# A post-norm attention and MoE layer: slot table by one-hot matmuls, routing positions for all tokens at once, x1 normalised by ScalarE, output projection in fp32

## The chip, the cores and the metric

The kernel runs on one core of a Trainium2 chip. The metric is its time on the device in microseconds, the median of three runs.

## The reference

The layer has 4 x 512 tokens of width 256, 16 attention heads of 16, and 16 experts with a hidden width of 512, of which each token uses two.

```python
x = hidden                                                   # [4, 512, 256]
qkv = einsum('bsh,oh->bso', x, w_qkv)                        # causal softmax attention over 16 heads
x = layernorm(x + einsum('bsh,oh->bso', attn, w_o))          # x1 in the kernel
logits = x @ router_w                                        # [2048, 16]
top_vals, top_ids = top_k(logits, 2)
probs = softmax(top_vals)                                    # the gates
for e in range(16):
    out += combine[:, e:e + 1] * (silu(x @ W1[e]) @ W2[e])   # only for the tokens whose top two hold e
x = layernorm(x + out)
```

## The kernel before

Attention comes first, in 16 groups of four heads; the expert weights are split into a high and a low bf16 part meanwhile. Then four token groups of 512 tokens (b = 0 to 3) go through the output projection, the residual, the first layernorm (x1), the router, the top two and the gates. Each token's two (token, expert) pairs get a position in a table with room for 128-row tiles of each expert, and 32 indirect DMAs of GpSimd store the token numbers at these positions in DRAM. When all have landed, one indirect DMA reads back the 48 rows in use, TensorE transposes them, and VectorE makes of them the gather and scatter indices. The 47 expert tiles follow: GpSimd gathers the rows of x1, TensorE goes through W1 and W2 of the tile's expert, whose number it has loaded into a register, and GpSimd scatters the results. A last stage adds the two gated results to x1 and normalises. TensorE takes its instructions in the order of the program, with project_out(b + 2) behind the router of b, and VectorE takes residual(b + 1) ahead of the routing of b and behind x1 of b.

Of the kernel before, what the change touches and what calls it, by code (L numbers as in the profile page):

```python
# [14 lines left out]
P = 128  # L15
B, S, H = 4, 512, 256
NH, HD = 16, 16
T = B * S
# [5 lines left out]
TOPK = 2  # L24
MOE_TILES = (TOPK * T + E * (P - 1)) // P
SLOT_TILES = T // P + 1
# [73 lines left out]
def post_norm_moe_layer(nc, x, xT, wqkvT, woT, router, W1, W2, out):  # L100
    ctx = ExitStack()
    with ctx:
# [3 lines left out]
        def sem(name):  # L106
# [6 lines left out]
        slot_scr = nc.dram_tensor("slot_scr", [E * SLOT_TILES * P, 1], I32, kind="Internal").ap()  # L113
# [12 lines left out]
        wo = sb("wo", [P, 2, KC, H], BF16)  # L126
# [19 lines left out]
        wo_f = wstg[:, 1536:2048].rearrange("p (c n) -> p c n", c=KC)  # L146
# [11 lines left out]
        aT = hold_v[:, 0:1024].bitcast(BF16).rearrange("p (a c n) -> p a c n", a=2, c=KC)  # L158
        r1 = hold_v[:, 2048:3072].rearrange("p (i n) -> p i n", i=QT)
# [20 lines left out]
        mv = sb("mv", [P, QT, 2], F32)  # L180
        ve = sb("ve", [P, QT], F32)
        rstd = sb("rstd", [P, QT], F32)
        warm = sb("warm", [P, 1], F32)
        mhalf = sb("mhalf", [P, QT], F32)
        lg = sb("lg", [P, QT, E], F32)
        top = sb("top", [P, QT, 8], F32)
        topi = sb("topi", [P, QT, 8], U32)
        topf = sb("topf", [P, QT, 2], F32)
        hot = hold_q[:, 1024:1536].rearrange("p (t k e) -> p t k e", t=TT, k=TOPK)
        anyb = sb("anyb", [P, QT, E], BF16)  # L190
        excl = sb("excl", [P, QT, E], BF16)
        total = sb("total", [P, E], BF16)
        pree = sb("pree", [P, QT, E], F32)
        prod = hold_q[:, 1536:2048].rearrange("p (t k e) -> p t k e", t=TT, k=TOPK)
        posf = sb("posf", [P, TT, TOPK], F32)
        posu = sb("posu", [P, TT, TOPK], U32)
        gate = sb("gate", [P, TT, TOPK], F32)
        gtmp = sb("gtmp", [P, 2, QT], F32)
        e_i = sb("e_i", [P, E], I32)
        e_f = sb("e_f", [P, E], F32)  # L200
        eoff = sb("eoff", [P, E], F32)
        e128 = sb("e128", [P, E], F32)
        j_i = sb("j_i", [P, MOE_TILES + 1], I32)
        j_f = sb("j_f", [P, MOE_TILES + 1], F32)
        tok = sb("tok", [P, TT, TOPK], I32)
        pcol_i = sb("pcol_i", [P, 1], I32)
        pcol = sb("pcol", [P, 1], F32)
        empty_i = sb("empty_i", [P, E * SLOT_TILES], I32)
        ones_f = sb("ones_f", [P, E], F32)
        cnt = sb("cnt", [P, E], F32)  # L210
        nt = sb("nt", [P, E], F32)
        binc = sb("binc", [P, E], F32)
        spare = sb("spare", [P, MOE_TILES + 1], F32)
        big = hold_v[:, 3072:3072 + (MOE_TILES + 1) * E]
        ef = sb("ef", [P, MOE_TILES + 1], F32)
        ei = sb("ei", [P, MOE_TILES + 3], I32)
        lep = sb("lep", [P, E], F32)
        used = sb("used", [P, E], F32)
        colf = sb("colf", [P, 4], F32)
        ei_tmp = sb("ei_tmp", [P, MOE_TILES + 1], U32)  # L220
        rowu = sb("rowu", [P, 1], U32)
        slots = hold_v[:, 3840:3968].bitcast(I32)
        slotf = hold_v[:, 3968:4096]
        gidx = sb("gidx", [P, MOE_TILES + 1], U32)
        yidx = sb("yidx", [P, MOE_TILES + 1], U32)
# [10 lines left out]
        empty_out = sem("empty_out")  # L236
# [10 lines left out]
        wch_hi, wch_lo, late_lo = sem("wch_hi"), sem("wch_lo"), sem("late_lo")  # L247
        aT_rdy, aT_hi, aT_lo, op_rdy, res_done, ln_step = (sem("aT_rdy"), sem("aT_hi"), sem("aT_lo"),
                                                           sem("op_rdy"), sem("res_done"), sem("ln_step"))
        var_rdy, rstd_rdy, x1_rdy, x1_hi, x1_lo, x1_out = (sem("var_rdy"), sem("rstd_rdy"), sem("x1_rdy"),  # L250
                                                           sem("x1_hi"), sem("x1_lo"), sem("x1_out"))
        x1T_rdy, x1T_cp, lg_rdy, rt = sem("x1T_rdy"), sem("x1T_cp"), sem("lg_rdy"), sem("rt")
        any_rdy, pre_rdy, pos_rdy, gexp_in, gexp, gate_done = (sem("any_rdy"), sem("pre_rdy"), sem("pos_rdy"),
                                                               sem("gexp_in"), sem("gexp"), sem("gate_done"))
        scat = sem("scat")
        cnt_rdy, plan, row_rdy, slot_in, slotT_in, slotT, gidx_rdy, ei_rdy = (
            sem("cnt_rdy"), sem("plan"), sem("row_rdy"), sem("slot_in"), sem("slotT_in"), sem("slotT"),
            sem("gidx_rdy"), sem("ei_rdy"))
# [45 lines left out]
        def _(sp):  # L304
# [9 lines left out]
            sp.dma_start(wo_f, woT.rearrange("(c p) n -> p c n", p=P)).then_inc(ld_w[1], 16)  # L314
# [3 lines left out]
            sp.wait_ge(cst, 1)  # L318
            sp.dma_start(slot_scr.rearrange("(p n) o -> p (n o)", p=P), empty_i[:, :]).then_inc(empty_out, 16)

# [34 lines left out]
            sp.wait_ge(w_lo, 2)  # L355
            load_stack(0)
            load_stack(1)
            sp.wait_ge(cst, 17)
# [22 lines left out]
            def late_fetch(n):  # L381
                if n < W_SLOTS:
                    sp.wait_ge(wch_lo, 2 * (A_CHUNKS - W_SLOTS + n + 1))
                else:
                    m = n - W_SLOTS
                    if m % 2 == 0:
                        sp.wait_ge(wch_lo, A_HALVES + m // 2 + 1)
                    else:
                        sp.wait_ge(late_lo, m // 2 + 1)
                src, stage, _ = w2_views(E // 2 + n, n % W_SLOTS)  # L390
                sp.dma_start(stage, src).then_inc(wch_in[n % W_SLOTS], 16)
# [36 lines left out]
        def _(pool):  # L428
# [7 lines left out]
            made(pool.memset(empty_i[:, :], TOPK * T))  # L436
# [11 lines left out]
            made(pool.iota(j_i[:, :], [[1, MOE_TILES + 1]], base=0, channel_multiplier=0))  # L448
            made(pool.iota(tok[:, :, :], [[TOPK * P, TT], [1, TOPK]], base=0, channel_multiplier=TOPK))
            made(pool.iota(pcol_i[:, :], [[1, 1]], base=0, channel_multiplier=1))  # L450
            made(pool.memset(mhalf[:, :], -0.5))
            made(pool.memset(total[:, :], 0.0))
# [27 lines left out]
            def norm_factor(b):  # L480
                pool.wait_ge(var_rdy, b + 1)
                pool.tensor_tensor(rstd[:, :], ve[:, :], mhalf[:, :], ALU.pow).then_inc(rstd_rdy, 1)

            def place_tokens(b):
                pool.wait_ge(pos_rdy, b + 1)
                for i in range(QT):
                    for k in range(TOPK):
                        t = QT * b + i
                        pool.indirect_dma_start(slot_scr, bass.IndirectOffsetOnAxis(ap=posu[:, t, k:k + 1], axis=0),  # L489
                                                tok[:, t, k:k + 1], None).then_inc(scat, 16)  # L490

            pool.wait_ge(empty_out, 16)
# [7 lines left out]
            pool.wait_ge(row_rdy, 1)  # L500
            pool.wait_ge(scat, 16 * TT * TOPK)
            pool.indirect_dma_start(slots[0:MOE_TILES + 1, :], None, slot_scr.rearrange("(r n) o -> r (n o)", n=P),
                                    bass.IndirectOffsetOnAxis(ap=rowu[0:MOE_TILES + 1, 0:1], axis=0)).then_inc(slot_in, 16)
            pool.wait_ge(gidx_rdy, 1)
            pool.wait_ge(yidx_rdy, 1)
# [9 lines left out]
            def scatter(j):  # L515
                pool.wait_ge(y_cp, j + 1)
                pool.indirect_dma_start(y_scr, bass.IndirectOffsetOnAxis(ap=yidx[:, j:j + 1], axis=0),  # L517
                                        ysb[:, j % 2, :], None).then_inc(y_out[j % 2], 16)
# [16 lines left out]
        def _(act):  # L535
            act.wait_ge(ld_w[0], 16)
            act.copy(wqkv[:, 0, :, :], wqkv_f).then_inc(w_hi, 1)
            for b in range(B):
                if b == 1:
                    act.wait_ge(ld_w[1], 16)  # L540
                    act.copy(wo[:, 0, :, :], wo_f).then_inc(w_hi, 1)
# [58 lines left out]
            def attention_high(b):  # L600
                for c in range(KC):
                    act.wait_ge(aT_rdy, KC * b + c + 1)
                    act.wait_ge(op_rdy, 2 * b)
                    act.copy(aT[:, 0, c, :], ps[:, c, :]).then_inc(aT_hi, 1)

            attention_high(0)
            attention_high(1)
            for b in range(B):
                act.wait_ge(x1_rdy, QT * (b + 1))
                if b > 0:  # L610
                    act.wait_ge(x1_out, 16 * b)
                act.copy(x1hl[:, :, 0:H], x1[:, QT * b:QT * (b + 1), :]).then_inc(x1_hi, 1)
# [3 lines left out]
                if b + 2 < B:  # L616
                    attention_high(b + 2)
                act.wait_ge(gexp_in, b + 1)
                act.activation(gtmp[:, 1, :], gtmp[:, 0, :], ACT.Exp).then_inc(gexp, 1)
                for n in (2 * b, 2 * b + 1):  # L620
# [3 lines left out]
                    act.copy(high, stage).then_inc(wch_hi, 1)  # L624

# [52 lines left out]
        def _(dve):  # L678
            dve.wait_ge(w_hi, 1)
            dve.tensor_tensor(wqkv[:, 1, :, :], wqkv_f, wqkv[:, 0, :, :], ALU.subtract).then_inc(w_lo, 1)  # L680
            for b in range(B):
                if b == 1:
                    dve.wait_ge(w_hi, 2)
                    dve.tensor_tensor(wo[:, 1, :, :], wo_f, wo[:, 0, :, :], ALU.subtract).then_inc(w_lo, 1)
# [3 lines left out]
            dve.wait_ge(cst, 15)  # L688
# [3 lines left out]
            dve.wait_ge(cst_v, 3)  # L692
            dve.tensor_scalar(eoff[:, :], e_f[:, :], float(SLOT_TILES * P), None, ALU.mult).then_inc(cst_v, 1)
            dve.tensor_scalar(e128[:, :], e_f[:, :], float(P), None, ALU.mult).then_inc(cst_v, 1)
            dve.scalar_tensor_tensor(spare[:, :], j_f[:, :], float(P), pcol[:, 0:1].to_broadcast([P, MOE_TILES + 1]),
                                     ALU.mult, ALU.add).then_inc(cst_v, 1)
            with dve.Fori(0, B) as b:
# [52 lines left out]
            def attention_low(b):  # L750
                for c in range(KC):
                    dve.wait_ge(aT_hi, KC * b + c + 1)
                    dve.tensor_tensor(aT[:, 1, c, :], ps[:, c, :], aT[:, 0, c, :], ALU.subtract).then_inc(aT_lo, 1)

            def residual(b):
                dve.wait_ge(ld_x1[b % 2], 16 * (b // 2 + 1))
# [22 lines left out]
            for b in range(B):  # L779
# [10 lines left out]
                if b + 2 < B:  # L790
                    attention_low(b + 2)
# [437 lines left out]
```

## Time and profile before

| | |
|---|---|
| median of 3 runs | 496.68 us (496.29 to 497.96) |
| the profiled execution | 496.33 us |
| its span | 493.9 us |
| busy PE, DVE, ACT, POOL | 365.9, 270.8, 218.5, 253.0 us |
| 8 subtractions of 128x1024 for the weights' low parts in the middle stage | 4 on GpSimd, 2.1 us each; 4 on VectorE, 1.2 us each |
| ScalarE's copy of 128x1024 (x1 to bf16) | 1.05 us |
| fp32 transposes, 8 of 128 columns | 1.04 us at a granted clock of 1.0, 1.97 us at 0.5 |
| router matmuls, 16 in fp32 | 1.96 us or 3.59 us, likewise |

PE is TensorE, DVE is VectorE, ACT is ScalarE, POOL is GpSimd. The span is what the profiler saw from the first to the last instruction; the time includes launch and end. From 260 to 310 us, the end of the middle stage, TensorE is busy for about 10 us and its granted clock is 0.50, the lower level of 1.2 GHz; in the expert tiles it is 1.00.

### The profile page before, as it was taken

Reading aid. Unit: us, or ns where it says so; the run is one execution under the profiler, and the core shown is the slowest. Engines: PE = TensorE matmul, PEld = TensorE weight load, DVE = VectorE, ACT = ScalarE, POOL = GpSimd, SP = SyncE. Lnnn points to the kernel's source line nnn. Section 1 sums busy time; section 2 is a strip of 40 time slices with the busy share of each in tenths; the row PEclk is TensorE's granted clock in tenths of the full one; section 3 lists DMA queues with packets and bytes.
Section 4 is the critical chain, followed back from the end, with each engine's and each line's share of the span. In section 5 each row is a group of like instructions: output and inputs, shape, how many; then the busy total and the mean of one; then the engine's idle time right before and its main releaser. Section 6 shows DMA issues by size and latency. Waiting matters only on the chain. (4 is left out here: it accounts for less than half of the span.)

```text
span 493.9 us, 9913 instructions
## 1 busy us (share of the span) xinstructions
PE 365.9 (74%) x3586; PEld 261.2 (53%) x3586; DVE 270.8 (55%) x630; ACT 218.5 (44%) x368; POOL 253.0 (51%) x303
## 2 busy tenths in 40 slices
PE   2996799999999999767443400899996899998000
PEld 0563254455455455346432400899996799997000
DVE  2633756787787787138997570334433234332394
ACT  2642056777777777923332400233332133333145
POOL 3000055666666676712677864566665366664050
PEclk9999559999999999998785555799999799999655
DMA  8799504545646543352463200223322123321815
GB/s 279 249 336 266 124 27 111 166 130 133 168 129 142 160 132 88 99 158 85 129 107 82 69 0 23 76 86 98 97 88 86 44 86 98 96 78 54 281 70 170
DMA packets 47729, 60.51 MB, mean 123 GB/s; under 512 B 6138, under 2 KB 37258, under 8 KB 47690
## 3 DMA queue, kind: packets, MB, share of 16 engines
q1 hardware_dynamic: 42122, 47.58, 33.5%
q0 software_dynamic: 5568, 12.37, 8.6%
q8 instruction: 29, 0.48, 0.4%
q14 instruction: 10, 0.08, 0.1%
HBM read 40.80 MB, written 18.90 MB: 121 GB/s over the span
## 5 line engine op out<-in xcount | busy, mean ns | idle before, releaser
L708 DVE TENSOR_REDUCE m<-ps 128x1 f32<-128x512 f32 (+3 forms) x176 | 102.8, 634 | 44.8 <-PE ps L985 44.7
L461 POOL TENSOR_SCALAR_AFFINE_SELECT w<-w 128x256 f32<-128x256 f32 x64 | 26.0, 406 | 101.8 <-ACT w L581 101.8
L1167 PE MATMUL ps<-w,wqkv 128*128 x564 | 70.5, 276 | 5.5 <-issue 5.4
L581 ACT ACTIVATE w<-ps 128x1024 f32<-128x1024 f32 (+1 forms) x64 | 58.5, 916 | 35.6 <-PE ps L1003 35.6
L883 DVE TENSOR_TENSOR wqkv<-wqkv 128x512 bf16<-128x512 f32 x47 | 32.5, 692 | 74.3 <-ACT wqkv L631 74.3
L1154 PE MATMUL ps<-hold_q,w 128*128 128x128 bf16 x1128 | 72.7, 222 | 0.1
L982 PE MATMUL ps<-w,hold_q 66*128 66x512 bf16 (+3 forms) x256 | 65.9, 328 | 7.7 <-DMA hold_q<-maskb 4.7
L1154 PEld LDWEIGHTS ps<-hold_q,w 128*128 x1128 | 67.0, 100 | 0.4 <-DVE hold_q L879 0.4
L511 POOL DMA_INDIRECT hold_v<-x_scr,gidx x47 | 45.1, 960 | 41.6 <-PE ps L1142 36.2
L631 ACT ACTIVATE wqkv<-ps 128x512 f32<-128x512 f32 x47 | 28.1, 598 | 82.7 <-PE ps L1154 82.7
L1167 PEld LDWEIGHTS ps<-w,wqkv 128*128 128x128 bf16 x564 | 53.7, 99 | 11.8 <-issue 5.6
L517 POOL DMA_INDIRECT y_scr<-hold_q,yidx x47 | 47.2, 1005 | 21.9 <-issue 12.5
L467 POOL TENSOR_TENSOR w<-hold_w,w 128x512 bf16<-128x512 f32 x48 | 55.4, 1155 | 1.9
L1003 PE MATMUL ps<-hold_q,w 68*128 68x512 bf16 (+3 forms) x256 | 52.9, 313 | 4.2 <-DMA hold_q<-mrow 3.3
L985 PE MATMUL ps<-maskb,identb 128*128 128x128 bf16 (+2 forms) x176 | 46.2, 263 | 0.0
L489 POOL DMA_INDIRECT slot_scr<-tok,posu x32 | 35.8, 1118 | 17.0 <-issue 8.5
L982 PEld LDWEIGHTS ps<-w,hold_q 66*128 66x128 bf16 x256 | 24.4, 103 | 37.1 <-DVE m L708 17.0
L637 ACT COPY hold_q<-ps 128x256 f32<-128x256 f32 x47 | 17.5, 372 | 43.4 <-PE ps L1167 41.8
L879 DVE COPY hold_q<-ps 128x512 bf16<-128x512 bf16 x47 | 19.9, 424 | 23.2 <-PE ps L1142 23.2
L1003 PEld LDWEIGHTS ps<-hold_q,w 68*128 68x128 bf16 x256 | 21.4, 101 | 21.3 <-issue 10.9
L938 PE MATMUL ps<-w,wqkv 128*128 (+1 forms) x96 | 23.3, 403 | 9.7 <-DVE w L687 9.7
L1017 PE MATMUL ps<-w,hold_v 128*32 128x512 f32 (+1 forms) x256 | 30.1, 591 | 0.0
(143 smaller groups left out, 500.9 us busy)
## 6 DMA issues: line engine op xcount, KB each, us to landing
hold_w<-W_dram SPq DMA_DIRECT2D x32, 512.0 KB, 5.1
q_scr<-w SPq DMA_DIRECT2D x16, 256.0 KB, 3.1
k_scr<-w SPq DMA_DIRECT2D x16, 256.0 KB, 3.3
hold_q<-q_scr SPq DMA_DIRECT2D x16, 256.0 KB, 3.8
w<-k_scr SPq DMA_DIRECT2D x16, 256.0 KB, 4.6
w<-y_scr SPq DMA_DIRECT2D x4, 1024.0 KB, 9.1
ax<-xT_dram SPq DMA_DIRECT2D x4, 512.0 KB, 7.5
x_scr<-hold_q SPq DMA_DIRECT2D x4, 512.0 KB, 5.0
```

What stands on the lines that cost most here:

```text
L467: pool.tensor_tensor(low, stage, high, ALU.subtract).then_inc(wch_lo, 1)
L489: pool.indirect_dma_start(slot_scr, bass.IndirectOffsetOnAxis(ap=posu[:, t, k:k + 1], axis=0), tok[:, t, k:k + 1], None).then_inc(scat, 16)
L511: pool.indirect_dma_start(xg[:, j % XRING, :], None, x1_scr, bass.IndirectOffsetOnAxis(ap=gidx[:, j:j + 1], axis=0)).then_inc(xg_in[j % XR ...
L517: pool.indirect_dma_start(y_scr, bass.IndirectOffsetOnAxis(ap=yidx[:, j:j + 1], axis=0), ysb[:, j % 2, :], None).then_inc(y_out[j % 2], 16)
L581: act.activation(dst, src, ACT.Exp, scale=1.0 / HD ** 0.5).then_inc(exp_done, 1)
L708: dve.tensor_reduce(m8[:, g % 2, heads[0]:heads[-1] + 1, i], bank, X, ALU.max).then_inc(bank_free, 1)
L883: dve.tensor_tensor(hlo[:, k, :], hf[:, k, :], hhi[:, k, :], ALU.subtract).then_inc(h_lo, 1)
L982: pe.matmul(bank[:, c * w:(c + 1) * w], qstk[0:MROW, g % STACKS, h, i * P:w], kstk[0:MROW, g % STACKS, h, 0:w], start=(c == 0), stop=False ...
L985: pe.matmul(diagonal, identb[:, :], maskb[:, 0:P].unsqueeze(1).to_broadcast([P, len(heads), P]), start=False, stop=True, skip_group_check= ...
L1003: ins = pe.matmul(banks[:, c * stride:c * stride + S - kt * P], kstk[0:MROW + 2, g % STACKS, h, kt * P:(kt + 1) * P], qstk[0:MROW + 2, g % ...
L1154: ins = pe.matmul(ps[:, 2 + k, f * P:(f + 1) * P], blocks[f, c, a], xgT[:, k, (r * KC + c) * P:(r * KC + c + 1) * P], start=(n == 0), stop ...
L1167: ins = pe.matmul(ps[:, 4 + k, 0:H], h[:, k, c * P:(c + 1) * P], blocks[c, r], start=(n == 0), stop=(n == len(terms) - 1))
```

## The change

- The output projection takes the fp32 attention output and fp32 weights in 8 matmuls for a token group, where it took 24 in bf16 parts. The low part of the attention output and of W_o is made no more.
- r1, the mean and variance have two buffers. GpSimd makes the scale and the shift of the layernorm, and ScalarE applies them.
- The logits of all groups stay in PSUM. The running counts of all tokens are accumulated by TensorE in one bank, and VectorE makes the positions and gates once, for all tokens.
- The slot table in DRAM, its fill, the 32 indirect stores and the read back are gone. VectorE makes for each of 32 sets of 128 (token, choice) pairs a one-hot of the place in the tile and a one-hot of the tile, scaled by the token number, in 94 instructions; 62 matmuls add their products up to the table in PSUM.
- The expert of each tile comes from one column that is transposed, behind the table, in place of a 48x16 comparison.
- All eight late low parts of the weights are made by GpSimd.

```diff
+        aT = hold_v[:, 0:1024].rearrange("p (c n) -> p c n", c=KC)
+        r1 = [v.rearrange("p (i n) -> p i n", i=QT) for v in (hold_v[:, 2048:3072], hold_q[:, 3072:4096])]
...
             def norm_factor(b):
-                pool.wait_ge(var_rdy, b + 1)
...
+                s = b % 2
+                pool.wait_ge(ln_step, 2 * QT * (b + 1))
+                pool.tensor_scalar(ve[:, s, :], mv[:, s, :, 1], EPS, None, ALU.add).then_inc(rstd_step, 1)
+                pool.tensor_scalar(shift[:, s, :], mv[:, s, :, 0], -1.0, None, ALU.mult).then_inc(rstd_step, 1)
+                pool.wait_ge(rstd_step, 3 * b + 1)
+                pool.tensor_tensor(rstd[:, s, :], ve[:, s, :], mhalf[:, :], ALU.pow).then_inc(rstd_step, 1)
+                pool.wait_ge(rstd_step, 3 * b + 3)
+                pool.tensor_tensor(shift[:, s, :], shift[:, s, :], rstd[:, s, :], ALU.mult).then_inc(rstd_rdy, 1)
             norm_factor(0)
             for b in range(B):
                 if b + 1 < B:
                     norm_factor(b + 1)
                 late_low(2 * b)
-                place_tokens(b)
...
+                late_low(2 * b + 1)
...
+            attention_copy(0)
+            attention_copy(1)
             for b in range(B):
-                act.wait_ge(x1_rdy, QT * (b + 1))
+                s, tiles = b % 2, slice(QT * b, QT * (b + 1))
+                act.wait_ge(rstd_rdy, b + 1)
+                for i in range(QT):
+                    ins = act.activation(x1[:, QT * b + i, :], r1[s][:, i, :], ACT.Identity, scale=rstd[:, s, i:i + 1],
+                                         bias=shift[:, s, i:i + 1])
+                ins.then_inc(x1_rdy, 1)
                 if b > 0:
                     act.wait_ge(x1_out, 16 * b)
-                act.copy(x1hl[:, :, 0:H], x1[:, QT * b:QT * (b + 1), :]).then_inc(x1_hi, 1)
+                act.wait_ge(x1_rdy, b + 1)
+                act.copy(x1hl[:, :, 0:H], x1[:, tiles, :]).then_inc(x1_hi, 1)
                 for c in range(KC):
                     act.wait_ge(x1T_rdy, KC * b + c + 1)
                     act.copy(x1T[:, c, :], ps[:, 4 + c, :]).then_inc(x1T_cp, 1)
                 if b + 2 < B:
-                    attention_high(b + 2)
-                act.wait_ge(gexp_in, b + 1)
-                act.activation(gtmp[:, 1, :], gtmp[:, 0, :], ACT.Exp).then_inc(gexp, 1)
+                    attention_copy(b + 2)
                 for n in (2 * b, 2 * b + 1):
                     act.wait_ge(wch_in[n % W_SLOTS], 16 * (TURNS + n // W_SLOTS + 1))
                     act.wait_ge(pv_done, QT * GROUPS)
                     _, stage, (high, _) = w2_views(E // 2 + n, n % W_SLOTS)
                     act.copy(high, stage).then_inc(wch_hi, 1)
+            act.wait_ge(gexp_in, B)
+            act.activation(gtmp[:, 1, :], gtmp[:, 0, :], ACT.Exp).then_inc(gexp, 1)
...
             def residual(b):
-                dve.wait_ge(ld_x1[b % 2], 16 * (b // 2 + 1))
+                s = b % 2
+                dve.wait_ge(ld_x1[s], 16 * (b // 2 + 1))
+                if b >= 2:
+                    dve.wait_ge(x1_rdy, b - 1)
                 for g in range(2):
                     dve.wait_ge(op_rdy, 2 * b + g + 1)
-                    dve.tensor_tensor(r1[:, 2 * g:2 * g + 2, :], ps[:, 2 + g, :].rearrange("p (i n) -> p i n", i=2),
-                                      xres[b % 2][:, 2 * g:2 * g + 2, :], ALU.add).then_inc(res_done, 1)
+                    dve.tensor_tensor(r1[s][:, 2 * g:2 * g + 2, :], ps[:, 2 + g, :].rearrange("p (i n) -> p i n", i=2),
+                                      xres[s][:, 2 * g:2 * g + 2, :], ALU.add).then_inc(res_done, 1)
                 for i in range(QT):
                     if i % 2 == 0:
                         dve.wait_ge(res_done, 2 * b + i // 2 + 1)
-                    dve.bn_stats(st[:, i, :], r1[:, i, :]).then_inc(ln_step, 1)
+                    dve.bn_stats(st[:, i, :], r1[s][:, i, :]).then_inc(ln_step, 1)
                 for i in range(QT):
                     dve.wait_ge(ln_step, 2 * QT * b + i + 1)
-                    dve.bn_aggr(mv[:, i, :], st[:, i, :]).then_inc(ln_step, 1)
...
+                    dve.bn_aggr(mv[:, s, i, :], st[:, i, :]).then_inc(ln_step, 1)
+            def route(b):
                 tiles = slice(QT * b, QT * (b + 1))
-                dve.wait_ge(rstd_rdy, b + 1)
...
                 dve.wait_ge(lg_rdy, b + 1)
-                chain(dve.tensor_copy(lg[:, :, :], ps[:, 6, 0:QT * E].rearrange("p (i e) -> p i e", e=E)))
+                lg = ps[:, 6, b * QT * E:(b + 1) * QT * E].rearrange("p (i e) -> p i e", e=E)
                 for i in range(QT):
                     ins = dve.max(top[:, i, :], lg[:, i, :])
                 chain(ins)
-                if b > 0:
-                    dve.wait_ge(gexp, b)
-                dve.tensor_tensor(gtmp[:, 0, :], top[:, :, 1], top[:, :, 0], ALU.subtract).then_inc(gexp_in, 1)
+                dve.tensor_tensor(gtmp[:, 0, tiles], top[:, :, 1], top[:, :, 0], ALU.subtract).then_inc(gexp_in, 1)
                 for i in range(QT):
                     ins = dve.max_index(topi[:, i, :], top[:, i, :], lg[:, i, :])
                 chain(ins)
-                chain(dve.tensor_copy(topf[:, :, :], topi[:, :, 0:2]))
...
+                chain(dve.tensor_tensor(hot[:, tiles, :, :], e_f[:, :].unsqueeze(1).unsqueeze(1).to_broadcast([P, QT, TOPK, E]),
+                                        topi[:, :, 0:TOPK].unsqueeze(3).to_broadcast([P, QT, TOPK, E]), ALU.is_equal))
+                dve.tensor_tensor(anyb[:, tiles, :], hot[:, tiles, 0, :], hot[:, tiles, 1, :], ALU.add).then_inc(any_rdy, 1)
+            residual(0)
+            for b in range(B):
                 if b + 1 < B:
-                    late_low(2 * b + 1)
+                    residual(b + 1)
+                dve.wait_ge(x1_hi, b + 1)
+                dve.tensor_tensor(x1hl[:, :, H:2 * H], x1[:, QT * b:QT * (b + 1), :], x1hl[:, :, 0:H],
+                                  ALU.subtract).then_inc(x1_lo, 1)
+                route(b)
...
-            dve.wait_ge(cnt_rdy, 1)
...
+            dve.wait_ge(pre_rdy, 1)
+            step(dve.tensor_scalar(cnt[:, 0, :], ps[:, 7, TT * E:(TT + 1) * E], float(P - 1), None, ALU.add))
+            step(dve.tensor_scalar(cnt[:, 1, :], cnt[:, 0, :], 7, None, ALU.logical_shift_right))
+            step(dve.tensor_copy(nt[:, :], cnt[:, 1, :]))
             step(dve.tensor_tensor_scan(binc[:, :], ones_f[:, :], nt[:, :], 0.0, ALU.mult, ALU.add))
-            step(dve.tensor_scalar(lep[:, :], binc[:, :], pcol[:, 0:1], None, ALU.is_le))
...
+            dve.tensor_scalar(lep[:, :], binc[:, :], pcol[:, 0:1], None, ALU.is_le).then_inc(plan, 1)
+            dve.tensor_tensor(first[:, :], binc[:, :], nt[:, :], ALU.subtract).then_inc(plan, 1)
...
+            dve.wait_ge(plan, kk[0])
+            dve.tensor_reduce(colf[:, 0:1], lep[:, :], X, ALU.add).then_inc(expert_of, 1)
+            step(dve.scalar_tensor_tensor(pos[:, :, :], first[:, :].unsqueeze(1).to_broadcast([P, TT, E]), float(P),
+                                          ps[:, 7, 0:TT * E].rearrange("p (t e) -> p t e", e=E), ALU.mult, ALU.add))
+            step(dve.tensor_tensor(prod[:, :, :, :], hot[:, :, :, :],
+                                   pos[:, :, :].unsqueeze(2).to_broadcast([P, TT, TOPK, E]), ALU.mult))
+            step(dve.tensor_reduce(posf[:, :, :], prod[:, :, :, :], X, ALU.add))
+            step(dve.tensor_copy(posu[:, 0, :, :], posf[:, :, :]))
+            step(dve.tensor_scalar(posu[:, 1, :, :], posu[:, 0, :, :], 7, None, ALU.logical_shift_right))
+            step(dve.tensor_copy(hi_f[:, :, :], posu[:, 1, :, :]))
+            step(dve.scalar_tensor_tensor(lo_f[:, :, :], hi_f[:, :, :], -float(P), posf[:, :, :], ALU.mult, ALU.add))
+            for t in range(TT):
+                for k in range(TOPK):
+                    n = TOPK * t + k
+                    dve.tensor_scalar(place[:, n, :], iota_b[:, :], lo_f[:, t, k:k + 1], None, ALU.is_equal)
+                    ins = dve.tensor_scalar(tile_of[:, n, 0, :], iota_b[:, 0:J], hi_f[:, t, k:k + 1], tok_f[:, k:k + 1],
+                                            ALU.is_equal, ALU.mult)
+                    if t > 0:
+                        ins = dve.tensor_scalar(tile_of[:, n, 1, :], iota_b[:, 0:J], hi_f[:, t, k:k + 1], float(TOPK * P * t),
+                                                ALU.is_equal, ALU.mult)
+                    ins.then_inc(pair_rdy, 1)
+            table = ps[:, 7, TABLE:TABLE + J]
+            dve.wait_ge(table_rdy, 1)
+            step(dve.tensor_scalar(ei_tmp[:, :], table, -1.0, 0.0, ALU.add, ALU.max))
             dve.tensor_scalar(gidx[:, :], ei_tmp[:, :], 1, None, ALU.logical_shift_right).then_inc(gidx_rdy, 1)
-            step(dve.scalar_tensor_tensor(ef[:, :], ps[:, 7, 0:J], float(TOPK * T), spare[:, :], ALU.is_ge, ALU.mult))
-            dve.tensor_tensor(yidx[:, :], ef[:, :], ps[:, 7, 0:J], ALU.add).then_inc(yidx_rdy, 1)
+            dve.wait_ge(expert_at, 1)
+            dve.tensor_scalar(ei[0:1, 2:], ps[0:1, 6, TABLE:TABLE + J], float(E - 1), None, ALU.min).then_inc(ei_rdy, 1)
+            step(dve.scalar_tensor_tensor(ef[:, :], table, 0.0, spare[:, :], ALU.is_equal, ALU.mult))
+            dve.scalar_tensor_tensor(yidx[:, :], table, -1.0, ef[:, :], ALU.add, ALU.add).then_inc(yidx_rdy, 1)
+            dve.wait_ge(gexp, 1)
+            dve.tensor_scalar(gtmp[:, 0, :], gtmp[:, 1, :], 1.0, None, ALU.add).then_inc(gate_step, 1)
+            dve.wait_ge(gate_step, 1)
+            dve.reciprocal(gate[:, :, 0], gtmp[:, 0, :]).then_inc(gate_step, 1)
+            dve.wait_ge(gate_step, 2)
+            dve.tensor_tensor(gate[:, :, 1], gate[:, :, 0], gtmp[:, 1, :], ALU.mult).then_inc(gate_step, 1)
...
             def project_out(b):
-                pe.wait_ge(aT_lo, KC * (b + 1))
+                pe.wait_ge(aT_cp, KC * (b + 1))
                 if b > 0:
                     pe.wait_ge(res_done, 2 * b)
                 for g in range(2):
                     for i in range(2 * g, 2 * g + 2):
-                        ins = three(ps[:, 2 + g, (i % 2) * H:(i % 2 + 1) * H],
-                                    lambda a, c: aT[:, a, c, i * P:(i + 1) * P], lambda r, c: wo[:, r, c, :])
+                        for c in range(KC):
+                            ins = pe.matmul(ps[:, 2 + g, (i % 2) * H:(i % 2 + 1) * H], aT[:, c, i * P:(i + 1) * P], wo[:, c, :],
+                                            start=(c == 0), stop=(c == KC - 1))
                     ins.then_inc(op_rdy, 1)
...
+            def counts(b):
+                pe.wait_ge(any_rdy, b + 1)
+                pe.matmul(ps[:, 7, b * QT * E:(b + 1) * QT * E], before[:, :],
+                          anyb[:, QT * b:QT * (b + 1), :].rearrange("p i e -> p (i e)"),
+                          start=(b == 0), stop=False, skip_group_check=True)
+                for t in range(QT * b, QT * (b + 1)):
+                    ins = pe.matmul(ps[:, 7, (t + 1) * E:(TT + 1) * E].rearrange("p (t e) -> p t e", e=E), onesb[:, :],
+                                    anyb[:, t, :].unsqueeze(1).to_broadcast([P, TT - t, E]),
+                                    start=False, stop=(t == TT - 1), skip_group_check=True)
+                if b == B - 1:
+                    ins.then_inc(pre_rdy, 1)
             for b in range(B):
-                pe.wait_ge(x1_rdy, QT * (b + 1))
+                pe.wait_ge(x1_rdy, b + 1)
                 for c in range(KC):
                     if b > 0:
                         pe.wait_ge(x1T_cp, KC * (b - 1) + c + 1)
                 if b + 2 < B:
                     turn_attention(b + 2)
                 pe.wait_ge(x1T_cp, KC * (b + 1))
+                if b > 0:
+                    pe.wait_ge(any_rdy, b)
                 for i in range(QT):
                     for c in range(KC):
-                        ins = pe.matmul(ps[:, 6, i * E:(i + 1) * E], x1T[:, c, i * P:(i + 1) * P], rout[:, c, :],
-                                        start=(c == 0), stop=(c == KC - 1))
+                        ins = pe.matmul(ps[:, 6, (QT * b + i) * E:(QT * b + i + 1) * E], x1T[:, c, i * P:(i + 1) * P],
+                                        rout[:, c, :], start=(c == 0), stop=(c == KC - 1))
                 ins.then_inc(lg_rdy, 1)
                 if b + 2 < B:
                     project_out(b + 2)
-                pe.wait_ge(any_rdy, b + 1)
...
+                if b > 0:
+                    counts(b - 1)
+            counts(B - 1)
+            pe.wait_ge(expert_of, 1)
+            pe.transpose(ps[0:1, 6, TABLE:TABLE + J], colf[0:J, 0:1], ident[0:J, 0:J]).then_inc(expert_at, 1)
+            for n in range(PAIRS):
+                pe.wait_ge(pair_rdy, n + 1)
+                parts = 1 if n < TOPK else 2
+                for a in range(parts):
+                    ins = pe.matmul(ps[:, 7, TABLE:TABLE + J], place[:, n, :], tile_of[:, n, a, :],
+                                    start=(n == 0 and a == 0), stop=(n == PAIRS - 1 and a == parts - 1))
+            ins.then_inc(table_rdy, 1)
```

## Rows read from the trace of the kernel before

**Rows 1.** The timeline of the middle stage: start us, us, engine, line, operation, idle before.

```profile
214.75 1.09 PE L1069 MATMUL ps<-ident,ax 128*128 128x128 f32 x8 [0.81 <-DVE ax L721]
...
247.70 2.79 PE L938 MATMUL ps<-wo,hold_v 128*128 128x256 bf16 x24
...
256.01 1.40 DVE L783 TENSOR_SCALAR ax<-hold_v,mv,rstd 128x256 f32<-128x256 f32 x4
...
272.29 1.40 DVE L783 TENSOR_SCALAR ax<-hold_v,mv,rstd 128x256 f32<-128x256 f32 x4
```

**Rows 2.** The same timeline, from the counts to the gather indices.

```profile
287.61 0.16 DVE L842 COPY cnt<-ps 128x16 f32<-128x16 f32 x1
...
303.58 0.19 DVE L870 TENSOR_SCALAR gidx<-ei_tmp 128x48 uint32<-128x48 uint32 x1
303.68 0.20 DVE L871 SCALAR_TENSOR_TENSOR ef<-ps,spare 128x48 f32<-128x48 f32 x1
```

**Rows 3.** The chain of waits, its last step before the expert tiles.

```profile
310.26 0.62 PE ps L1142 x4
```

More of the change, by code:

```diff
@@ L25 @@
 MOE_TILES = (TOPK * T + E * (P - 1)) // P
-SLOT_TILES = T // P + 1
+J = MOE_TILES + 1
+TABLE = 288
+CONSTANTS = 16
+PAIRS = T // P * TOPK
 EPS = 1e-5
@@ L197, in post_norm_moe_layer @@
+        lo_f = sb("lo_f", [P, TT, TOPK], F32)
         gate = sb("gate", [P, TT, TOPK], F32)
-        gtmp = sb("gtmp", [P, 2, QT], F32)
+        gtmp = sb("gtmp", [P, 2, TT], F32)
         e_i = sb("e_i", [P, E], I32)
         e_f = sb("e_f", [P, E], F32)
[L201 to L205, printed above, removed]
+        j_i = sb("j_i", [P, J], I32)
@@ L206, in post_norm_moe_layer @@
+        j_f = sb("j_f", [P, J], F32)
+        iota_i = sb("iota_i", [P, P], I32)
+        iota_b = sb("iota_b", [P, P], BF16)
+        tok_i = sb("tok_i", [P, TOPK], I32)
+        tok_f = sb("tok_f", [P, TOPK], F32)
         pcol_i = sb("pcol_i", [P, 1], I32)
         pcol = sb("pcol", [P, 1], F32)
-        empty_i = sb("empty_i", [P, E * SLOT_TILES], I32)
         ones_f = sb("ones_f", [P, E], F32)
-        cnt = sb("cnt", [P, E], F32)
+        cnt = sb("cnt", [P, 2, E], U32)
         nt = sb("nt", [P, E], F32)
+        first = sb("first", [P, E], F32)
@@ L221, in post_norm_moe_layer @@
[L221 to L225, printed above, removed]
+        colf = sb("colf", [P, 1], F32)
+        ei_tmp = sb("ei_tmp", [P, J], U32)
+        gidx = sb("gidx", [P, J], U32)
+        yidx = sb("yidx", [P, J], U32)
         ps = ctx.enter_context(nc.psum_tensor("ps", [P, 8, 512], F32))
@@ L516, in scatter @@
                 pool.wait_ge(y_cp, j + 1)
+                if j == 0:
+                    pool.wait_ge(yidx_rdy, 1)
                 pool.indirect_dma_start(y_scr, bass.IndirectOffsetOnAxis(ap=yidx[:, j:j + 1], axis=0),
@@ L803, in _ @@
                 chain(ins)
-                chain(dve.tensor_copy(topf[:, :, :], topi[:, :, 0:2]))
-                hb = hot[:, tiles, :, :]
-                for i in range(TOPK):
-                    ins = dve.tensor_tensor(hb[:, :, i, :], e_f[:, :].unsqueeze(1).to_broadcast([P, QT, E]),
-                                            topf[:, :, i:i + 1].to_broadcast([P, QT, E]), ALU.is_equal)
-                chain(ins)
-                chain(dve.tensor_tensor(anyb[:, :, :], hb[:, :, 0, :], hb[:, :, 1, :], ALU.add))
@@ L811, in _ @@
-                chain(dve.tensor_copy(excl[:, 0, :], total[:, :]))
-                for i in range(1, QT):
-                    chain(dve.tensor_tensor(excl[:, i, :], excl[:, i - 1, :], anyb[:, i - 1, :], ALU.add))
-                dve.tensor_tensor(total[:, :], excl[:, QT - 1, :], anyb[:, QT - 1, :], ALU.add).then_inc(any_rdy, 1)
-                dve.wait_ge(gexp, b + 1)
-                chain(dve.tensor_scalar(gtmp[:, 0, :], gtmp[:, 1, :], 1.0, None, ALU.add))
-                chain(dve.reciprocal(gate[:, tiles, 0], gtmp[:, 0, :]))
@@ L819, in _ @@
-                dve.tensor_tensor(gate[:, tiles, 1], gate[:, tiles, 0], gtmp[:, 1, :], ALU.mult).then_inc(gate_done, 1)
-                dve.wait_ge(pre_rdy, b + 1)
-                chain(dve.tensor_tensor(pree[:, :, :], ps[:, 7, 0:QT * E].rearrange("p (i e) -> p i e", e=E),
-                                        eoff[:, :].unsqueeze(1).to_broadcast([P, QT, E]), ALU.add))
-                for i in range(TOPK):
-                    ins = dve.tensor_tensor(prod[:, 0:QT, i, :], hb[:, :, i, :], pree[:, :, :], ALU.mult)
@@ L826, in _ @@
-                chain(ins)
-                chain(dve.tensor_reduce(posf[:, tiles, :], prod[:, 0:QT, :, :], X, ALU.add))
-                dve.tensor_copy(posu[:, tiles, :], posf[:, tiles, :]).then_inc(pos_rdy, 1)
-                if b + 1 < B:
-                    late_low(2 * b + 1)
+                chain(dve.tensor_tensor(hot[:, tiles, :, :], e_f[:, :].unsqueeze(1).unsqueeze(1).to_broadcast([P, QT, TOPK, E]),
+                                        topi[:, :, 0:TOPK].unsqueeze(3).to_broadcast([P, QT, TOPK, E]), ALU.is_equal))
@@ L1103, in _ @@
                     project_out(b + 2)
-                pe.wait_ge(any_rdy, b + 1)
-                pe.matmul(ps[:, 7, 0:QT * E], before[:, :], anyb[:, :, :].rearrange("p i e -> p (i e)"), start=True, stop=False)
-                pe.matmul(ps[:, 7, 0:QT * E], onesb[:, :], excl[:, :, :].rearrange("p i e -> p (i e)"),
-                          start=False, stop=True).then_inc(pre_rdy, 1)
-            pe.wait_ge(gate_done, B)
-            pe.matmul(ps[:, 6, 0:E], onesb[:, :], total[:, :], start=True, stop=True).then_inc(cnt_rdy, 1)
-            J = MOE_TILES + 1
-            pe.wait_ge(slotT_in, 1)
-            pe.transpose(ps[:, 7, 0:J], slotf[0:J, :], ident[0:J, 0:J]).then_inc(slotT, 1)
-            pe.wait_ge(wch_lo, A_HALVES + E // 4)
-            pe.wait_ge(late_lo, E // 4)
+                if b > 0:
[10 more added lines that the diff above has]
+            ins.then_inc(table_rdy, 1)
+            pe.wait_ge(wch_lo, A_HALVES + E // 2)
             pe.wait_ge(ei_rdy, 1)
```

168 lines of the change are left out of this document (42 added, 126 removed).

## The prediction

> The change acts between attention and the expert tiles. That stretch runs from 214.75 to 310.26, 95.5 us, and holds little large work: it is a chain through five engines, one token group after another. The groups follow each other 16.3 us apart [rows 1], since x1 of the next group stands on VectorE behind the routing of the last, with one r1 buffer. After the counts come 16 us until the gather indices [rows 2]: the last of 32 indirect stores, the store's landing, a read back and a turn. Then TensorE spends 6.7 us on loading expert numbers and addresses before its first tile [rows 2, 3].
>
> The change takes all 32 indirect stores, the read back, the gates and the bf16 split of the attention output off this path, and lets the residual and ScalarE's normalising run one group ahead. Each engine then has some 7 to 9 us of work in a group, so I put the period at 9 us: three periods save 3 x 7.3 = 22 us. The projection in fp32 costs about what the 24 bf16 matmuls did, 2.8 us [rows 1]; two pipeline fills more in place of the overlap give back some 3 us. Added ahead of the gather: positions for all tokens, about 4 us, and 94 small VectorE instructions. Independent ones start 0.10 us apart [rows 2], a bit more for 128 columns: 94 x 0.13 = 12 us, with TensorE's small matmuls beside them. That is 16 us where 16 us stood, no gain. The expert numbers are now ready only after the table, 0.7 us more ahead of the 6.7 us.
>
> Sum: 496.7 - 22 + 3 + 1 = about 478 us. The expert tiles stay as they are.
>
> The strongest way to a slower time is that the 94 instructions take 0.3 us each, as GpSimd's eight subtractions hold VectorE up, and that a TensorE at 1.2 GHz keeps the period at 15 us: 496.7 - 4 + 16 = 509 us.
>
> I predict 478 us, with 468 to 488 us, and chances of 0.96 for faster, 0.02 for the same, 0.02 for slower.

## The result and the profile after

The changed kernel takes 473.21 us (473.17 to 473.42) against 497.12 us before on the same chip: a ratio of 0.952, 95% interval 0.9502 to 0.9538, so 23.9 us faster. The profiled execution's span falls from 493.9 to 471.4 us. The page of the changed kernel, its busy times and the slices of TensorE and of its clock:

```profile
span 471.4 us, 9987 instructions
...
PE 375.8 (80%) x3627; PEld 266.6 (57%) x3627; DVE 257.1 (55%) x630; ACT 225.8 (48%) x380; POOL 228.7 (49%) x285
...
PE   1997889999999999888885336999995999997000
...
PEclk9999558999999999989985556999997999999555
```

The busy times hardly tell of the change: TensorE does 10 us more, VectorE 14 us less. The time is in where the work stands. From the timeline of the changed kernel, the lines that answer to [rows 1] (start us, us, engine, line, operation, idle before):

```profile
213.53 1.09 PE L1030 MATMUL ps<-ident,ax 128*128 128x128 f32 x8 [0.81 <-DVE ax L705]
...
223.38 2.08 ACT L591 ACTIVATE ax<-hold_v,shift,rstd 128x256 f32<-128x256 f32 x4 [2.76 <-POOL shift L476]
...
229.37 3.70 PE L1040 MATMUL ps<-wo,hold_v 128*128 128x256 f32 x16
...
230.24 2.08 ACT L591 ACTIVATE ax<-hold_q,shift,rstd 128x256 f32<-128x256 f32 x4
...
239.75 2.07 ACT L591 ACTIVATE ax<-hold_v,shift,rstd 128x256 f32<-128x256 f32 x4 [2.28 <-POOL shift L476]
...
246.69 2.08 ACT L591 ACTIVATE ax<-hold_q,shift,rstd 128x256 f32<-128x256 f32 x4 [0.19 <-POOL shift L476]
```

The four L591 lines are x1 of the groups 0 to 3. They come 6.9, 9.5 and 6.9 us apart, 23.3 us in all; before it was 48.3 us (223.95 to 272.29). The projection (L1040) takes 3.70 us where [rows 1] have 2.79 us; each of its 8 fp32 matmuls shows as two records.

From the counts to the first expert tile, same timeline, answering to [rows 2] and [rows 3]:

```profile
258.46 0.17 DVE L786 TENSOR_SCALAR cnt<-ps 128x16 uint32<-128x16 f32 x1 [0.46 <-PE ps L1055]
...
262.52 0.26 DVE L811 TENSOR_SCALAR hold_v<-iota_b,lo_f 128x128 bf16<-128x128 bf16 x1
...
278.30 0.25 DVE L815 TENSOR_SCALAR hold_v<-iota_b,hi_f 128x48 bf16<-128x48 bf16 x1
...
279.15 0.19 DVE L822 TENSOR_SCALAR gidx<-ei_tmp 128x48 uint32<-128x48 uint32 x1
...
286.80 1.03 PE L1120 MATMUL ps<-identb,hold_v 128*128 128x128 bf16 x8 [7.93 <-issue]
```

Counts to gather indices is now 20.7 us, 4.7 us more than before, and 15.8 us of it lie between the first and the last of the 94 one-hot instructions. So the difference, section by section:

| from | to | before | changed | difference |
|---|---|---|---|---|
| start of the profile | middle stage | 214.75 | 213.53 | -1.2 |
| middle stage | x1 of group 0 | 9.20 | 9.85 | +0.65 |
| x1 of group 0 | x1 of group 3 | 48.34 | 23.31 | -25.0 |
| x1 of group 3 | counts | 15.32 | 11.77 | -3.6 |
| counts | gather indices | 15.97 | 20.69 | +4.7 |
| gather indices | first tile | 6.68 | 7.65 | +1.0 |
| first tile | end | 183.6 | 184.6 | +1.0 |

The first row is no effect that can be put down to the change: two kernels with the same code up to this point, the kernel before and the first of the experiments below, begin the stage at 214.75 and 213.57 us.

The stretch from x1 of group 0 to x1 of group 3 as the windows view has it, first before, then changed:

```profile
223.95:272.29 48.34, 25.23 (x166) 22.14 (x166) 42.40 (x148) 14.97 (x22) 29.12 (x23) 0.72 0.39 97
...
223.38:246.69 23.31, 19.81 (x128) 17.57 (x126) 18.30 (x63) 19.98 (x31) 16.05 (x17) 0.95 0.49 147
```

After the length stand the busy times of PE, its weight loads, DVE, ACT and POOL, then the granted clock of TensorE. VectorE's busy time falls from 42.4 to 18.3 us and GpSimd's from 29.1 to 16.1 us; the granted clock is 0.95 in place of 0.72.

### The profile page after: what moved, and what is told of

The parts are those of the page before. It is cut to its first block, busy times and chain, and to the rows that moved or that the text cites. A ratio compares the mean times of both kernels' runs of the same rounds, so it can differ in the third digit from the quotient of the medians.

```text
span 471.4 us, 9987 instructions
## 1 busy us (share of the span) xinstructions
PE 375.8 (80%) x3627; PEld 266.6 (57%) x3627; DVE 257.1 (55%) x630; ACT 225.8 (48%) x380; POOL 228.7 (49%) x285
## 4 chain that ended last, share of the span: by engine, by line
PE 64%; DVE 17%; DMA 7%; ACT 4%; issue 4%; SPq 1%; POOL 1%; ACTq 0%
PE ps L1132 14%; PE ps L1145 13%; PE ps L978 8%; PE ps L943 8%; PE ps L964 7%; PE ps L899 5%; DVE m L692 4%; PE ps L946 3%; PE ps L1120 2%; DVE w L878 2%; PE ps L987 2%; DMA hold_q<-mrow 2%; DVE hold_v L812 1%; DMA hold_q<-maskb 1%; DMA w<-y_scr 1%
## 5 line engine op out<-in xcount | busy, mean ns | idle before, releaser
L692 DVE TENSOR_REDUCE m<-ps 128x1 f32<-128x512 f32 (+3 forms) x176 | 102.9, 635 | 42.7 <-PE ps L946 42.6
L499 POOL DMA_INDIRECT y_scr<-hold_q,yidx x47 | 46.5, 989 | 22.9 <-issue 12.2
L565 ACT CAST w<-hold_w 128x512 bf16<-128x512 f32 x48 | 29.3, 611 | 0.0
```

Source lines behind the costliest of these rows:

```text
L692: dve.tensor_reduce(m8[:, g % 2, heads[0]:heads[-1] + 1, i], bank, X, ALU.max).then_inc(bank_free, 1)
```

## Experiments: what held the groups apart

Two things in the kernel before could keep the token groups 16.1 us apart. VectorE made x1 of the next group behind the whole routing of the last. GpSimd made the layernorm's factor of group b + 2 behind the eight indirect stores of group b. Theory: both are bounds, and both must go. Rivals: one of them was the whole bound; or the shorter routing was. The kernel before was timed again beside the experiments, at 497.60 us and 496.94 us; the gains below go by these, and distances from the changed kernel by its 473.21 us.

### ScalarE's normalising and two buffers, alone

The kernel before with

```diff
-        r1 = hold_v[:, 2048:3072].rearrange("p (i n) -> p i n", i=QT)
+        r1 = [v.rearrange("p (i n) -> p i n", i=QT) for v in (hold_v[:, 2048:3072], hold_q[:, 3072:4096])]
...
-                    dve.tensor_scalar(x1[:, QT * b + i, :], r1[:, i, :], mv[:, i, 0:1], rstd[:, i:i + 1],
-                                      ALU.subtract, ALU.mult).then_inc(x1_rdy, 1)
...
+                    ins = act.activation(x1[:, QT * b + i, :], r1[s][:, i, :], ACT.Identity, scale=rstd[:, s, i:i + 1],
+                                         bias=shift[:, s, i:i + 1])
```

> The kernel before, with one part of the change alone: ScalarE normalises x1, and r1, mean and variance have two buffers. Main theory: the groups stood 16.1 us apart because x1 waited behind the routing on VectorE AND because GpSimd needs some 14.7 us a group of its own (8 indirect stores of 1.26 us, a subtraction of 2.1 us, the layernorm's factor of 1.1 us and more). With the first bound gone the second stays, so this part alone brings little: 4 to 6 us faster, about 491 to 493 us. Rival A: VectorE's order was the whole bound; then the groups move up by over 20 us and the kernel takes 470 to 477 us, as the 32 stores at the end hide nothing. Rival B: x1's place never mattered; then it is within 1 us of before.

Measured: 491.84 us, ratio 0.9878 (0.984 to 0.9915), 5.8 us faster. x1 of group 0 to x1 of group 3 takes 42.6 us. The timeline of GpSimd in this kernel, around the factor of group 2:

```profile
246.98 0.95 POOL L496 DMA_INDIRECT slot_scr<-tok,posu  x1 [0.31 <-issue]
248.24 0.96 POOL L496 DMA_INDIRECT slot_scr<-tok,posu  x1 [0.30 <-issue]
249.27 0.24 POOL L484 TENSOR_SCALAR ve<-mv 128x4 f32<-128x4 f32 x1
```

The stores start 1.26 us apart, and the factor starts in the moment the eighth is done, though its input (the statistics of group 2) ended at 242.05 us. ScalarE's x1 follows at 251.17 us, with 3.89 us of idle time put down to GpSimd. One bound is gone and the other holds. The whole gain is in the range expected, and neither rival came.

### The stores left out, alone and with ScalarE's normalising

The kernel before, and the kernel of the last experiment, each with

```diff
                 late_low(2 * b)
-                place_tokens(b)
 
             pool.wait_ge(row_rdy, 1)
-            pool.wait_ge(scat, 16 * TT * TOPK)
...
-            step(dve.tensor_scalar(ei_tmp[:, :], ps[:, 7, 0:J], float(TOPK * T - 1), None, ALU.min))
+            step(dve.tensor_scalar(ei_tmp[:, :], spare[:, :], float(TOPK * T - 1), None, ALU.min))
...
-            dve.tensor_tensor(yidx[:, :], ef[:, :], ps[:, 7, 0:J], ALU.add).then_inc(yidx_rdy, 1)
+            dve.tensor_scalar(yidx[:, :], ef[:, :], 0.0, None, ALU.add).then_inc(yidx_rdy, 1)
```

> The kernel before with the 32 indirect stores of token numbers, and the wait for them, left out; the read back of the table stays. The gather and scatter indices are counted up instead of read from the table, so the tiles hold other tokens than they should; their number and sizes are the same. Main theory (two bounds, VectorE's order and GpSimd's stores): VectorE still holds x1 behind the routing, so x1 of group 0 to x1 of group 3 still takes 42 to 48 us (before: 48.3, changed kernel: 23.3), and only the end of the stage gains, some 8.5 us between counts and gather indices; in all 9 to 14 us faster, 483 to 488 us. Rival (GpSimd's stores were the whole bound): the groups close up to under 35 us and it takes 471 to 476 us.

> The same without stores, with ScalarE's normalising and the two buffers as well: both bounds gone, with routing, gates and late subtractions still on VectorE for each group as in the kernel before, and the output projection in bf16 parts. The tiles hold other tokens than they should. Main theory: the two bounds need to go together; x1 of group 0 to x1 of group 3 falls from 42.6 us (ScalarE's normalising alone) to 28 to 34 us, set by some 11 us a group of work on VectorE, and the kernel takes 470 to 476 us, which is 16 to 22 us less than with ScalarE's normalising alone and 10 to 15 us less than without the stores alone. Rival (the regrouped routing is what closed the groups up): the groups stay over 38 us and it takes over 480 us.

Measured: 484.75 us without the stores, ratio 0.9758 (0.974 to 0.9777); 472.45 us without the stores and with ScalarE's normalising, ratio 0.9501 (0.948 to 0.9521). Without the stores alone, the timeline has x1 of the four groups at

```profile
223.00 1.38 DVE L781 TENSOR_SCALAR ax<-hold_v,mv,rstd 128x256 f32<-128x256 f32 x4
...
238.28 1.38 DVE L781 TENSOR_SCALAR ax<-hold_v,mv,rstd 128x256 f32<-128x256 f32 x4
...
254.36 1.37 DVE L781 TENSOR_SCALAR ax<-hold_v,mv,rstd 128x256 f32<-128x256 f32 x4
...
269.79 1.38 DVE L781 TENSOR_SCALAR ax<-hold_v,mv,rstd 128x256 f32<-128x256 f32 x4
```

which is still 46.8 us from the first to the last: GpSimd is free and VectorE's order holds the groups where they were. The 12.2 us that this kernel gains are mostly at the end of the stage, where counts to gather indices is 7.0 us in place of 16.0; it stores no token numbers and waits for none, and these 9 us say nothing of the distance of the groups. With both bounds gone the four stand at

```profile
224.04 2.07 ACT L617 ACTIVATE ax<-hold_v,shift,rstd 128x256 f32<-128x256 f32 x4 [2.84 <-POOL shift L489]
...
234.83 2.07 ACT L617 ACTIVATE ax<-hold_q,shift,rstd 128x256 f32<-128x256 f32 x4
...
247.63 2.08 ACT L617 ACTIVATE ax<-hold_v,shift,rstd 128x256 f32<-128x256 f32 x4
...
259.24 2.07 ACT L617 ACTIVATE ax<-hold_q,shift,rstd 128x256 f32<-128x256 f32 x4
```

35.2 us, 1.2 us above the expected range; the total is in it. The table of the two bounds:

| | with the stores | without |
|---|---|---|
| VectorE makes x1 | 48.3 us; 497 us | 46.8 us; 484.75 us |
| ScalarE makes x1 | 42.6 us; 491.84 us | 35.2 us; 472.45 us |

The first number is x1 of group 0 to x1 of group 3, from one profile each; the second is the kernel. Alone the two bring 1.6 and 5.7 us of the first number, together 13.1 us. In the 35.2 us VectorE is busy for 31.3 us, by the windows view of that kernel: its routing, gates and low parts are the likeliest bound now, which is read from this number and not from a run of its own.

```profile
224.04:259.24 35.20, 23.74 (x158) 20.45 (x156) 31.25 (x120) 20.52 (x35) 12.78 (x15) 0.75 0.38 120
```

The granted clock is 0.75 here and 0.72 in the kernel before, so a faster TensorE is not what brought the 13.1 us. The last step, from 35.2 us to the changed kernel's 23.3 us, goes with a clock of 0.95, and no run parts the shorter work of VectorE from it.

This kernel takes 472.45 us, no more than the changed kernel, although its groups take 11.9 us longer: with its indices counted up it goes from counts to gather indices in 6.9 us, where the changed kernel needs 20.7 us to make its table.

### The changed kernel with VectorE normalising again

```diff
+                dve.wait_ge(rstd_rdy, b + 1)
+                for i in range(QT):
+                    ins = dve.tensor_scalar(x1[:, QT * b + i, :], r1[s][:, i, :], rstd[:, s, i:i + 1], shift[:, s, i:i + 1],
+                                            ALU.mult, ALU.add)
+                ins.then_inc(x1_rdy, 1)
                 if b + 1 < B:
                     residual(b + 1)
```

and ScalarE's four operations taken out.

> The changed kernel with this part undone: VectorE normalises x1 again, at the head of its loop and so behind the routing of the group before; the two buffers stay. Main theory: x1 of the next group then starts only when the routing of the last is done, some 10 us a period in place of 7.8, so 5 to 8 us slower: 478 to 481 us. Rival (VectorE's order was the whole bound): the groups fall back to 16 us apart and it takes over 490 us. Rival (no bound at all): within 1 us of the changed kernel, 473 us.

Measured: 483.47 us, ratio to before 0.9714 (0.9676 to 0.9751), so 10.3 us slower than the changed kernel. The direction is the main theory's, the size is 2.5 us beyond its range: x1 of group 0 to group 3 takes 34.0 us, 11.3 us a period where I had worked out 10. Part of the difference is that VectorE's normalising of group 1 takes 3.19 us beside GpSimd's subtractions and 1.38 us in the other groups.

### The changed kernel with 32 stores added

```diff
+            def place_tokens(b):
+                pool.wait_ge(any_rdy, b + 1)
+                for i in range(QT):
+                    for k in range(TOPK):
+                        t = QT * b + i
+                        pool.indirect_dma_start(slot_scr, bass.IndirectOffsetOnAxis(ap=tok[:, t, k:k + 1].bitcast(U32), axis=0),
+                                                tok[:, t, k:k + 1], None).then_inc(scat, 16)
...
                 late_low(2 * b)
                 late_low(2 * b + 1)
+                place_tokens(b)
```

> The changed kernel with 32 indirect stores added to GpSimd, 8 behind each group's top two, of token numbers to a DRAM tensor that nothing reads; nothing but the end of the kernel waits for their landing. Main theory: the issue of the stores on GpSimd is a bound of its own on the groups, as the layernorm's factor of group b + 2 stands behind the stores of group b: x1 of group 3 comes some 16 us later, and the last eight stores end just ahead of the gather indices, so 13 to 20 us slower, 486 to 493 us. Rival (the stores cost only by the wait for their landing and the read back, which this kernel has not): less than 3 us slower.

Measured: 496.07 us, ratio to before 0.9961 (0.9941 to 0.9982): 22.9 us slower than the changed kernel, more than expected. The timeline of ScalarE at group 2 and group 3:

```profile
248.84 1.09 ACT L605 ACTIVATE ax<-hold_v,shift,rstd 128x256 f32<-128x256 f32 x2 [9.66 <-POOL shift L480]
...
265.02 2.07 ACT L605 ACTIVATE ax<-hold_q,shift,rstd 128x256 f32<-128x256 f32 x4 [3.33 <-POOL shift L480]
271.11 1.04 ACT L611 CAST hold_q<-ax 128x1024 bf16<-128x1024 f32 x1 [4.02 <-DMA x_scr<-hold_q]
```

x1 of group 2 waits 9.66 us for GpSimd's factor, which is the bound in question, and the groups 0 to 3 now take 39.9 us, 16.6 us more. The last line is what I had not expected: the bf16 copy of group 3 waits 4.02 us more, for the DMA of x1 of group 2 to land. So the chain of waits of this kernel goes through two stores of x1, from 239.77 to 271.11 us, and not through the factor:

```profile
239.77 13.65 DMA x_scr<-hold_q
...
255.81 15.27 DMA x_scr<-hold_q
```

In the changed kernel such a store of 512 KB lands within 2.9 to 4.5 us. In this kernel the stores thus hold the groups in two ways that it does not part: by GpSimd's time, and by the late landing.

A further 4.1 us lie between counts and gather indices (24.8 us in place of 20.7). GpSimd's last two subtractions now fall there, and a VectorE operation of 16 columns (0.17 us in the changed kernel) takes 4.27 us beside them and ends as they end:

```profile
279.30 4.27 DVE L801 TENSOR_SCALAR cnt<-cnt 128x16 uint32<-128x16 uint32 x1
279.32 4.21 POOL L470 TENSOR_TENSOR w<-hold_w,w 128x1024 bf16<-128x1024 f32 x2
```

### The changed kernel with the projection in bf16 parts

```diff
-                        for c in range(KC):
-                            ins = pe.matmul(ps[:, 2 + g, (i % 2) * H:(i % 2 + 1) * H], aT[:, c, i * P:(i + 1) * P], wo[:, c, :],
-                                            start=(c == 0), stop=(c == KC - 1))
+                        ins = three(ps[:, 2 + g, (i % 2) * H:(i % 2 + 1) * H],
+                                    lambda a, c: aT[:, a, c, i * P:(i + 1) * P], lambda r, c: wo[:, r, c, :])
...
+            def attention_low(b):
+                for c in range(KC):
+                    dve.wait_ge(aT_hi, KC * b + c + 1)
+                    dve.tensor_tensor(aT[:, 1, c, :], ps[:, c, :], aT[:, 0, c, :], ALU.subtract).then_inc(aT_cp, 1)
```

> The changed kernel with the output projection in bf16 parts again: 24 matmuls in place of 16 passes of fp32 a group, the low part of the attention output on VectorE, W_o split in the prologue. Main theory: the projection takes 0.9 us less on TensorE, VectorE takes 1.3 us more in each group and 1.3 us in the first, and attention starts about 1 us later; net 1 to 4 us slower, 474 to 477 us. Rival (fp32 costs more than it saves, as TensorE's 3.7 us a group stand on the path): 1 to 3 us faster, 470 to 472 us.

Measured: 479.59 us, ratio to before 0.9625 (0.9588 to 0.9662): 6.4 us slower than the changed kernel, beyond the 1 to 4 us expected. x1 of group 0 to group 3 takes 27.0 us, 3.7 us more, as VectorE has the low part back in each group. Middle stage to x1 of group 0 is 9.76 against 9.85 us, so the cheaper matmuls and the subtraction cancel there. Another 2.3 us are a later start of the stage (215.81 us). The eight kernels here begin it between 213.5 and 215.8 us, those with the split of W_o at 213.6 to 215.8 us and those without at 213.5 to 215.2 us, so these 2.3 us stay unassigned.

## Why the prediction was right, and where its steps missed

The change was forecast at 478 us, within 468 to 488 us and faster with a chance of 0.96; it measured 473.2 us, 23.9 us faster.

**The main cause.** The four token groups between attention and the expert tiles close up: from x1 (the output of the first layernorm) of group 0 to x1 of group 3 it took 48.3 us before and takes 23.3 us now. That is 25.0 us, against 23.9 us in all; the smaller pieces nearly cancel. Two bounds held the groups apart. VectorE made x1 behind the routing of the group before: with ScalarE's normalising and a second buffer put into the kernel before, the groups took 42.6 us and the kernel 491.8 us. GpSimd made the layernorm's factor behind eight indirect stores that start 1.26 us apart: with the stores left out of the kernel before, and the indices counted up in place of the table, the groups took 46.8 us and the kernel 484.8 us. With both in one kernel they took 35.2 us and 472.5 us: 13.1 us where the two alone add up to 7.3 us. The last 11.9 us, from 35.2 to 23.3 us, come with the rest of the change. Work leaves VectorE in each group (the positions and the gates, now made once; the low part of the attention output; the late weights' low parts), and its busy time in this stretch is 18.3 us where it was 31.3 us. TensorE's granted clock is 0.95 in place of 0.75 there, and how much of the 11.9 us that is was not tried. Of the pieces only the projection in fp32, which drops the low part of the attention output, was taken back by itself: 3.7 us.

**The period of the groups** was forecast at 9 us, to save 22 us; it is 7.8 us, and saves 25.0 us. The 9 us came from 7 to 9 us of work of each engine in a group; it is 5.4 to 6.7 us (busy times of 16.1 us for GpSimd to 20.0 us for ScalarE over three periods). The reason that I gave for the old distance, that x1 stood on VectorE behind the routing with one buffer, was half of it. I counted the stores' leaving among the things taken off the path, but did not see that they held the groups apart by themselves, nor that one bound without the other is worth little. The changed kernel with 32 such stores added, which nothing reads, took 496.1 us, 22.9 us more: 16.6 us of them in the groups, where x1 waits for GpSimd's factor and the bf16 copy of x1 then waits for the store of the group before to land, and 4.1 us behind the groups, where a VectorE operation of 16 columns takes 4.27 us beside two of GpSimd's subtractions. So this run alone does not price GpSimd's time; that rests on the two runs of the kernel before without the stores. With VectorE normalising again it took 483.5 us, 10.3 us more.

**Two pipeline fills that give 3 us back**, in place of the old overlap of the groups, did not come. The way to x1 of group 0 is 0.65 us longer. Neither projection changes it: the kernel with bf16 parts and the one in fp32 stand at 9.76 and 9.85 us. From the statistics of group 0 to its x1 it is 2.0 us in place of 1.4 us, as GpSimd has two more small operations, which is most of it. Behind x1 of group 3 the stage is 3.6 us shorter, not longer. By the timelines the gates, the running sums and the positions of the last group have left that stretch, and with them a 16-column copy of VectorE that took 2.79 us beside GpSimd's subtraction; this was not tried by itself. So this term had the wrong sign, with some 6 us between forecast and measurement.

**The projection in fp32** was put at 2.8 us; it takes 3.7 us of TensorE at the full granted clock, 16 records of 0.23 us against 24 of 0.12 us. It still pays: with bf16 parts the kernel is 6.4 us slower, 3.7 us of them in the groups and 2.3 us in a later start that stays unassigned. The forecast took the time of TensorE for the price, and the price was VectorE's.

**The one-hot table** was put at 0.13 us for each of 94 instructions, 12 us; they start 0.17 us apart and take 15.8 us. The positions ahead of them take 4.1 us, as forecast, and 0.9 us more behind the last one-hot were not in the sum. So the stretch from the counts to the gather indices is 20.7 us and not the 16 us that stood there and were forecast again. The 0.10 us that the forecast started from was a gap between two operations of 48 columns without a pointer to a scalar for each partition; these have one or two of them, and 128 columns in a third of them. The slot table taken by itself thus costs 4.7 us; what it buys is GpSimd.

**The expert numbers** were forecast to come 0.7 us later: the step from gather indices to the first tile grew from 6.68 to 7.65 us. **The expert tiles** were forecast to stay; first tile to end is 183.6 and 184.6 us.

**The closeness of the total is in part luck.** The fills came out some 6 us better than forecast and the period 3 us better, the table 4.7 us worse and the expert tiles 1 us worse; so 478 us is 5 us off, while single terms are off by up to 6 us, some one way and some the other.

**The slower way** had two parts. One was 94 instructions at 0.3 us because GpSimd's subtractions hold VectorE up. It did not occur, as the subtractions were done at 256.8 us, ahead of the one-hots at 262.5 us. The other was a TensorE at 1.2 GHz that keeps the period at 15 us. The granted clock was 1.00 up to x1 of group 2, 0.82 from there to x1 of group 3, and 0.50, the lower level, from x1 of group 3 to the first expert tile. So it fell only in the last period, which is 6.9 us; the router's 16 matmuls took 3.46 us in group 2 and 1.96 us in group 1.

The holding up itself is real and lies in the groups. In the changed kernel:

```profile
229.50 4.23 POOL L466 TENSOR_TENSOR w<-hold_w,w 128x1024 bf16<-128x1024 f32 x2
...
230.02 1.64 DVE L759 TENSOR_TENSOR gtmp<-top 128x4 f32<-128x4 f32 x1
```

A VectorE subtraction of 4 columns takes 1.64 us beside GpSimd's, and 0.21 us in group 1, where no such subtraction runs beside it. The Trainium skill (SBUF — State Buffer, Who interferes with whom) says that a VectorE instruction with two inputs in SBUF contends with a GpSimd instruction that reads SBUF, and that the one that comes later waits for the whole of the other's instruction; this trace agrees, with 1.64 us ending as the first of GpSimd's two 2.1 us subtractions ends. In group 1 GpSimd's power of 4 columns, listed with 1.04 us, began 0.01 us ahead of the VectorE operation and did not hold it. Four held operations stand on the changed kernel's chain of waits (1.64, 1.59, 2.00 and 1.10 us); against 0.21, 0.29, 1.19 and 0.21 us for the same ones in other groups, that is some 4.4 us, by my estimate from these rows. The change did not bring them: in the kernel before, such holds stand in each group too, as the 16-column copy of 1.98 us in group 0 that takes 0.17 us in group 1.

## What to carry to other kernels

Where groups of work follow each other at a fixed distance, list for each in-order engine what stands ahead of the next group's first step, not only for the busiest: two engines can hold the same distance, and freeing one of them then closed four groups up by 1.6 or 5.7 us where freeing both closed them up by 13.1 us. Price a row of small operations by an operation of the same kind and operands, and price an operation moved between engines by what it frees on the engine that sets the distance.

## What the runs showed of the hardware

- Small indirect stores delay an unrelated large one. The four stores of x1, 512 KB each and issued by SyncE, landed within 2.9 to 4.8 us in the five kernels without the indirect stores of token numbers. With these they took up to 9.6 us in the kernel before, up to 12.0 us with ScalarE's normalising alone (2.9 us each in the same kernel without the stores), and 13.7 and 15.3 us for two of them in the changed kernel with the stores added. Where on the way of the DMA the delay arises was not tried.
- An indirect store of 128 numbers of 4 bytes holds GpSimd for 0.96 us, and a row of them starts 1.26 us apart, even where nothing waits for them to land.
- GpSimd's subtraction of 128x1024 holds VectorE up in operations of one tensor input too: a copy of 16 bf16 columns took 1.98 us beside it and 0.17 us without it in the kernel before, and an operation of 16 uint32 columns took 4.27 us beside two of them, where the stores were added to the changed kernel, and 0.17 us in the changed kernel.
